# Score banks of 512 columns, and the older group's work placed behind the scores

## The diff under test

Two edits in the attention stage. The score bank goes from two of 1024 columns to four of 512, so each exponential covers at most 512 columns and each query block has up to four row sums to add instead of two. And `flushB(1)` moves from the head of a query block to the place after its scores and exponentials are listed, ahead of its row-sum and scaling instructions.

```diff
@@ plan_bnd
-            P.guard_wait("tensor", "ps_P0")
+            P.guard_wait("tensor", "ps_S0")
...
-            P.set_guard("ps_P0", ve, bnd_ve)
+            P.set_guard("ps_S0", ve, bnd_ve)
@@ the loop over groups
             for qbi in range(4):
-                flushB(1)
                 qb = 4 * g + qbi
                 K = (qb + 1) * 128
                 nbs = (K + 511) // 512
...
-                nbs2 = (K + 1023) // 1024
                 P.guard_wait("scalar", f"lcols{qbi % 2}")
-                for nb in range(nbs2):
-                    n0 = nb * 1024
-                    n1 = min(K, n0 + 1024)
-                    pk = (bank_cur + nb) % 2
-                    b0 = pk * 1024
+                for nb in range(nbs):
+                    n0 = nb * 512
+                    n1 = min(K, n0 + 512)
+                    bk = (bank_cur + nb) % 4
+                    b0 = bk * 512
                     diag = (n1 == K)
-                    P.guard_wait("tensor", f"ps_P{pk}")
+                    P.guard_wait("tensor", f"ps_S{bk}")
 
                     def t_s(...):
-                        i = None
-                        for s0 in range(n0, n1, 512):
-                            s1 = min(n1, s0 + 512)
-                            i = t.matmul(ps_S[:, b0 + s0 - n0:b0 + s1 - n0],
-                                         qg[:, qbi * 128:(qbi + 1) * 128],
-                                         kth[:, s0:s1], start=True,
-                                         stop=not (diag and s1 == n1))
+                        i = t.matmul(ps_S[:, b0:b0 + (n1 - n0)],
+                                     qg[:, qbi * 128:(qbi + 1) * 128],
+                                     kth[:, n0:n1], start=True, stop=not diag)
...
-                    P.set_guard(f"ps_P{pk}", se, se.n)
-                bank_cur = (bank_cur + nbs2) % 2
+                    P.set_guard(f"ps_S{bk}", se, se.n)
+                bank_cur = (bank_cur + nbs) % 4
                 if qbi == 3:
                     P.set_guard(f"q{qsl}", pe, pe.n)
+                flushB(1)
...
-                def v_li(vv, nbs2=nbs2, ab=ab, qbi=qbi):
+                def v_li(vv, nbs=nbs, ab=ab, qbi=qbi):
                     a = st3[:, ab:ab + 1]
-                    for nb in range(1, nbs2):
+                    for nb in range(1, nbs):
                         vv.tensor_add(a, a, st3[:, ab + nb:ab + nb + 1])
                     i = vv.reciprocal(st3[:, 2 + qbi % 2:3 + qbi % 2], a)
```

## The program it belongs to

```python
xn = layernorm(x)                                   # x: (8, 2048, 2048), float32
qkv = xn @ W_qkv + b_qkv                            # 16 heads of 128
att = softmax(where(causal, q @ k.T / sqrt(128), -inf))
attn = (att @ v) @ W_out + b_out
probs = softmax(xn @ gate_w); top 2 of 8 experts, normalized, times alpha
ffn = sum_e combine[:, e] * (gelu(xn @ fc1_w[e] + fc1_b[e]) @ fc2_w[e] + fc2_b[e])
out = x + attn + ffn
```

## Where the time went without the edit

| what | value |
|---|---|
| device time | 7127.64 us |
| the profiled execution's own time | 7138.23 us |
| its span (slowest core) | 7136.6 us |
| TensorE matmul busy | 5760.9 us (81%) |
| VectorE busy | 1397.1 us (20%) |
| ScalarE busy | 762.9 us (11%) |
| 2000 to 2200 us (attention): TensorE, VectorE, ScalarE busy | 108.93, 73.79, 53.56 of 200 us |
| 2000 to 2200 us: granted TensorE clock | 0.63 |

### One profiled run, no edit

The page is one execution under the profiler, slowest core; times in us unless marked ns, Lnnn a source line. Parts: engine busy times, 40 slices in busy tenths (PEclk is TensorE's granted clock), DMA queues, the critical chain, the costliest instruction groups (busy, mean ns, idle before and its releaser), DMA issues.

```text
span 7136.6 us, 67423 instructions; the slowest of 8 cores (7112.0 to 7136.6 us)
## 1 busy us (share of the span) xinstructions
PE 5760.9 (81%) x26321; PEld 2468.8 (35%) x26321; DVE 1397.1 (20%) x2356; ACT 762.9 (11%) x1139; POOL 550.4 (8%) x697
## 2 busy tenths in 40 slices
PE   2987892555555545669999999999599999999998
PEld 1432341222222212224444434444244444444443
DVE  5011003333333310011111112121111121211111
ACT  2100011222222200000000000000000000000000
POOL 0000000000000000011011110101010101110110
PEclk9987895666666668889999999999799999999999
DMA  3532402001000043376556564736664746565563
GB/s 101 70 55 39 77 36 70 24 24 34 24 25 24 15 88 97 95 136 82 60 66 77 61 79 53 92 48 82 152 74 56 87 51 80 59 83 59 67 76 83
DMA packets 737973, 474.45 MB, mean 66 GB/s; under 512 B 671984, under 2 KB 672128, under 8 KB 727424
## 3 DMA queue, kind: packets, MB, share of 16 engines
q0 software_dynamic: 642688, 310.67, 35.9%
q1 hardware_dynamic: 86000, 125.90, 5.8%
q10 hardware_dynamic: 8976, 33.56, 1.3%
HBM read 696.81 MB, written 75.50 MB: 108 GB/s over the span
## 4 chain that ended last, share of the span: by engine, by line
PE 78%; DVE 8%; issue 6%; DMA 5%; ACT 3%; DVEq 1%; ACTq 0%; POOL 0%; SPq 0%; another core or an unknown queue 0%; POOLq 0%
PE psB L90 40%; PE psA L90 37%; DVE st L90 2%; ACT p_sb L90 2%; DVE p_sb L90 2%; DVE pT_sb L90 1%; DMA ct_sb<-ctxT_d 1%; DMA acc_sb<-out 1%; DMA wo_sb<-w_out 1%; DVE o_sb L90 1%; DVE knm_sb L90 1%; ACT hT_sb L90 0%; DMA out<-acc_sb 0%; ACT ev_sb L90 0%; DVEq L89 0%
## 5 line engine op out<-in xcount | busy, mean ns | idle before, releaser
L90 PE MATMUL psA<-xnc_sb,f_sb 128*128 128x512 bf16 x8192 | 1816.8, 380 | 123.5 <-DMA acc_sb<-out 123.5
L90 PE MATMUL psB<-f_sb,hT_sb 128*128 128x512 bf16 x8192 | 1848.7, 384 | 47.4 <-ACT hT_sb L90 47.4
L90 DVE SCALAR_TENSOR_TENSOR acc_sb<-psB,comb_sb,acc_sb 128x1024 f32<-128x1024 f32 x512 | 657.2, 1284 | 3416.5 <-PE psB L90 3416.5
L90 PEld LDWEIGHTS psA<-xnc_sb,f_sb 128*128 128x128 bf16 x8192 | 782.9, 98 | 1139.1 <-issue 232.0
L90 PEld LDWEIGHTS psB<-f_sb,hT_sb 128*128 128x128 bf16 x8192 | 788.0, 99 | 1092.0 <-issue 209.3
L90 POOL DMA_DIRECT2D f_sb<-fc_w x512 | 435.2, 861 | 3137.3 <-PE psB L90 1850.5
L90 ACT ACTIVATE hT_sb<-psA 128x1024 bf16<-128x1024 f32 x256 | 261.9, 1023 | 3690.5 <-PE psA L90 3690.5
L90 PE MATMUL psB<-ident_sb,p_sb 128*128 128x128 bf16 x2176 | 299.4, 292 | 329.2 <-DVE p_sb L90 169.8
L90 ACT ACTIVATE p_sb<-psA,bnd_sb 128x1024 bf16<-128x1024 f32 (+7 forms) x384 | 332.0, 865 | 1026.5 <-PE psA L90 1008.1
L90 PE MATMUL psB<-pT_sb,vh_sb 128*128 128x512 bf16 (+3 forms) x640 | 217.8, 517 | 171.8 <-DVE p_sb L90 171.1
L90 PEld LDWEIGHTS psB<-ident_sb,p_sb 128*128 128x128 bf16 x2176 | 190.9, 126 | 438.8 <-issue 438.7
(11 more groups left out here) (93 smaller groups left out, 1762.6 us busy)
## 6 DMA issues: line engine op xcount, KB each, us to landing
f_sb<-fc_w POOLq DMA_DIRECT2D x512, 512.0 KB, 11.7
xt_sb<-x SPq DMA_DIRECT2D x16, 1024.0 KB, 5.3
wqk_sb<-w_qkv POOLq DMA_DIRECT2D x32, 512.0 KB, 11.3
x_sb<-x SPq DMA_DIRECT2D x16, 1024.0 KB, 9.2
out<-o_sb SPq DMA_DIRECT2D x16, 1024.0 KB, 5.2
acc_sb<-out SPq DMA_DIRECT2D x2, 8192.0 KB, 40.5
out<-acc_sb SPq DMA_DIRECT2D x2, 8192.0 KB, 27.7
qT_d<-ev_sb ACTq DMA_DIRECT2D x16, 512.0 KB, 9.5
```

Source lines behind the costliest of these rows:

```text
L90: instr = getattr(engine, name)(*a, **kw)
```

## Timing with the edit

The kernel now needs 3.3% less time.

The changed kernel takes 0.9668 of the time of the kernel before (95% interval 0.9637 to 0.9700). Against 7127.64 us that is 6891 us, 237 us less. Executions in which one die ran at a clearly lower TensorE clock than the other are left out of every ratio and time given from here on; with them the plain median is 6941.96 us. In the profiled execution of the changed kernel the slowest core, core 0, took 6940.4 us; core 4 took 6885.6 us, against 7126.1 us in the profile of before.

The account below looks back on a forecast made before the run. The prediction took attention to be bound by TensorE waiting in list order for the softmax chain, not by any engine. Its terms summed to -215 us in its stretch, -235 over all 64 groups: 6895 us, from 6780 to 7030 us.

Parts of the forecast that it names:

- its stretch: The part of attention between 1300 and 2600 us that the forecast summed; it lacks a tenth of the 64 groups.
- three terms for the place: Attention, TensorE's waits: -105 us for the product with V, -65 for copies of transposes, -70 for first transposes behind next scores.
- I count nothing for that: TensorE's granted clock of 0.63 may rise a little with fewer pauses; no gain was counted.
- the banks: Score banks in attention: -25 us of bank waits, +50 us given back by the longer chain before the first transposes.
- called hidden: Split exponentials were taken as hidden behind TensorE, except about 0.85 us in a group's last block, where on the path.
- The unit prices: Splitting one 1024-column exponential costs 0.46 us plus a gap; one add costs 0.16 us plus a gap.
- The strongest route to a slower kernel: All 256 extra exponentials and adds on the path (220 us), only the product's 105 us won: about 7240 us.

## Review

### Why the prediction was right, and which of its terms were not

The forecast was 6895 us, from -235 us in attention; the measured ratio gives 6891 us, and attention on one core (core 4, as everywhere below) fell from 1359.9 to 1114.3 us, by 245.6 us. The mechanism was right: TensorE waited for a chain of other engines, and the move takes most of that waiting away. That the total came out within 4 us is luck: a gain of 79 us was left out, and a cost was put some 70 us too low.

**The main cause is the move of the older group's work behind the scores and ahead of the scaling.** With the move alone, and the two banks of 1024 columns kept, the kernel took 0.9554 of the time before (6837.47 and 6787.86 us), and attention fell by 343.9 us to 1016.0 us. With the four banks alone it took 1.0134 of the time before (7226 us), and attention grew by 97.4 us. The two sum to -246.5 us, and both edits together measured -245.6 us.

**Why the move helps was read rightly.** TensorE executes in list order, and in the kernel before the product of the probabilities with V stood right behind the scores of a block and waited for that block's scaling (3.40 us before it started at 2003.76 us; the next scores, listed behind it, started at 2007.42 us). It needs no such thing: it waited for everything that VectorE had been given so far. With that one wait made exact (only the copies of its transposes out of PSUM) and nothing moved, the kernel took 0.9752 of the time before, and attention fell by 174.3 us. Of this, 152 us are the product's own pause (175.7 to 23.8 us), and 26 us are TensorE's busy time, more of which fell at the full clock; the other pauses grew by 4 us. For the whole change the forecast had counted about 105 us for this wait in its stretch, 115 us for all groups. Under the whole change the product's wait for VectorE's scaling fell by 109 us (174.6 to 65.9), with 13.0 us now shown under an exponential as releaser; with the move alone it fell by 133 us, with 14.3 us so shown.

**VectorE's order is part of it, not TensorE's alone.** In one kernel TensorE had the move's order, but the copies and the product were listed behind the scaling of the block whose scores had just been issued. It took 7164.84 us, no faster than before (7129.64 and 7132.45 us in the same session). The wait for copies rose from 152.4 to 249.9 us, and the product's wait for a scaling stayed (174.6 and 179.1 us). Two things differ there from the move: the copies' place, and which scaling the product waits for. No run separates them.

**The pauses that the move removes were sized rightly.** The forecast had three terms for the place, in its stretch 105 us for the product, 65 us for the copies and 70 us for first transposes covered by the next scores; over all groups (times 235/215) that is 115, 71 and 77 us, together 262 us (240 x 235/215). With the move alone the idle time in front of the product fell by 118 us (175.7 to 57.2), the wait for copies by 72 us (152.4 to 80.5) and that of the transposes for a scaling by 76 us (167.9 to 92.3). TensorE's pauses in all, the stretch less its busy time, went from 1359.9 - 728.2 = 631.7 us to 1016.0 - 648.8 = 367.2 us, by 264.5 us.

**The step that failed is "I count nothing for that", the clock.** With the move alone TensorE was also busy 79.4 us less for the same matmuls (728.2 to 648.8 us), at a mean granted clock of 0.70 of full speed in place of 0.63. The clock has two levels, 1.2 and 2.4 GHz; of the busy time, 617.2 us fell at the lower one before and 444.9 us with the move alone, 111.1 and 204.0 us at the higher one. Counted at full speed that is 420 and 426 us, so the 79 us are the clock's, within the few us that missing records leave open. The matmuls of the product took 453 ns in the mean in place of 515 ns. The Trainium skill, "TensorE: Matmul & The Clock Gate", section "HAM oscillation — how this bites in real kernels", describes a matmul kernel whose repeated waits for DMA put the array back to the half clock, so that each burst starts slowly. The waits here are for VectorE; this pair of traces agrees in direction, with 0.63 and 0.70.

**The second mis-sized term is the banks**: +25 us by the forecast in its stretch (-25 of bank waits, +50 of a longer chain in front of the first transposes), 27 us over all groups; measured were +97.4 us alone and +98.3 us on top of the move (1016.0 to 1114.3 us). On top of the move, the bank wait fell only by 16 us (43.0 to 27.1). The transposes waited 33 us longer for the scaling (92.3 to 125.7 us), where the forecast had 50 us, but the product waited 25 us longer as well (41.4 to 65.9 us) and the copies 12 us (80.5 to 92.5 us), which the forecast had called hidden. TensorE's busy time gave 41.8 us back (648.8 to 690.7 us, clock 0.70 to 0.67). In all 56 us are pauses and 42 us busy time.

**The unit prices behind it held, a little high.** The forecast took 0.46 us plus a gap to split an exponential of 1024 columns, and 0.85 us with the add that it brings. In the traces two of 512 columns take 2 x 0.87 = 1.74 us from start to start; one of 1024 columns is followed by the next after 1.29 us (1992.10 and 1993.39 us in the timeline of before). That is 0.45 us more, gaps included. Added to it are up to two adds for a block, 0.26 us apart, so a split costs about 0.71 us. The Trainium skill, "VectorE: DVE Perf Modes", section "The TRN2 errata — SBUF-src ops pay a fixed extra latency per instruction", gives ScalarE reading PSUM 172 cycles plus the elements over a mode factor, at 1.2 GHz. With a factor of 1 that is, as an estimate, 570 ns for 512 columns; the trace shows 0.69 us for this exponential with a row sum, so the measured figure decides. The slope agrees: 1.11 - 0.69 = 0.42 us for 512 more columns, against an estimate of 0.43 us.

The strongest route to a slower kernel, all 256 extra exponentials and adds on the path (220 us), was a little under half real: the banks alone cost 97 us. It could not prevail against the 344 us of the move.

### What to carry to other kernels

Where one engine feeds a chain of others and comes back to its result, look at what is listed between the two ends on every engine of the chain, and put independent work there; the same work on the right side of the scores but on the wrong side of VectorE's scaling gained nothing (7164.84 us, against 7130 us before). A wait on "everything issued so far" is worth replacing by a wait on the one result that is needed: here it alone was worth 2.5%. Whether it still gains anything on top of the move was not run. Time the parts of a mixed edit apart: one half of this one cost 98 us of what the other half won.

### What the runs showed that was not expected

TensorE's busy time moved by as much as some of the waits: 728.2 us before, 648.8 us with the move alone, 690.7 us with the four banks added, for the same matmuls. The mean granted clock of a stretch tells only part of this, since it counts the pauses too. With the product's wait made exact the mean stayed at 0.63, yet the busy time at full speed rose from 111.1 to 132.6 us and the busy time in all fell by 26 us; what shrank beside it were pauses at full speed (231.8 to 173.9 us). Nor does the clock follow the sum of the pauses: with the banks alone the pauses grew by 98 us, and the clock (0.64) and the busy time (727.1 us) stayed. Where the pauses lie may matter; no run here separates that, and it stays open. So does the share of the banks' cost that belongs to the extra adds rather than to the extra exponentials.
